# Fused decoder layer: attention scores beside mLSTM heads 4 to 11 instead of 6 to 13, the maxima's rows sent one by one, routing places in three parts

## The diff under test

The attention scores run beside heads 4 to 11, so that heads 12 to 15 have none beside them. The transposes of the maxima come beside head 12, behind the decay matmuls of head 14 instead of ahead of them. SyncE sends the high row as soon as it is written, and the low row after it; in the same way the high rows of `q_stack` are sent before the low part of q and k is ready. `place_rows` is cut into three functions, beside heads 1, 2 and 3; `place_shares` moves from head 9 to head 13, while ScalarE's exponential for it stays beside head 7.

```diff
-        FIRST_S, MAXIMA_AT = 6, 6 + H // 2
+        FIRST_S, MAXIMA_AT = 4, 4 + H // 2
         FIRST_NUM, FIRST_HID = 10, 13
-        RANKS_AT, PLACES_AT, SHARES_AT = 1, 3, 9
+        RANKS_AT, PLACES_AT, GAP_AT, SHARES_AT = 1, 1, 7, 13
...
             for row, part in enumerate(order):
+                if part is None:
+                    continue
...
                     wait(sp, qk_hi_done, b, 2)
+                    stack(sp, q_stack, qkT_hi, qkT_lo, None, q_in, ("hi", "hi", None))
                     wait(sp, qk_lo_done, b, 2)
-                    stack(sp, q_stack, qkT_hi, qkT_lo, None, q_in, Q_ROWS)
+                    stack(sp, q_stack, qkT_hi, qkT_lo, None, q_in, (None, None, "lo"))
 
                     wait(sp, m_hi_done, b, 1)
+                    sp.dma_start(q_stack[96:97, :, :].bitcast(F32), m_hi[:, :].bitcast(F32)).then_inc(m_in.sem, 16)
                     wait(sp, m_lo_done, b, 1)
-                    for row, src in ((96, m_hi), (97, m_lo)):
-                        sp.dma_start(q_stack[row:row + 1, :, :].bitcast(F32), src[:, :].bitcast(F32))\
-                            .then_inc(m_in.sem, 16)
+                    sp.dma_start(q_stack[97:98, :, :].bitcast(F32), m_lo[:, :].bitcast(F32)).then_inc(m_in.sem, 16)
...
-                        if h == SHARES_AT - 2 and w is not None:
+                        if h == GAP_AT and w is not None:
                             exp_gap()
...
                 def place_rows():
 
-                    step = Steps(dve, place_step, w)
+                    place_own()
+                    place_chosen()
+                    place_pairs()
+
+                step = Steps(dve, place_step, w) if w is not None else None
+
+                def place_own():
...
+                def place_chosen():
...
+                def place_pairs():
...
                             if w is not None and h == PLACES_AT:
-                                place_rows()
+                                place_own()
+                            if w is not None and h == PLACES_AT + 1:
+                                place_chosen()
+                            if w is not None and h == PLACES_AT + 2:
+                                place_pairs()
...
                             for k in scored_beside(h):
                                 s_mm(k)
-                            if h == MAXIMA_AT:
-                                transpose_maxima()
                         if h + 2 < H:
                             decay_mm(h + 2)
+                        if b is not None and h == MAXIMA_AT:
+                            transpose_maxima()
```

## The program it belongs to

```python
def _softmax_attention(x):           # 16 heads of 32, 4 KV heads, rotary on half of each head
    scores = jnp.einsum('bshd,bthd->bhst', q, k) * scale
    attn = jax.nn.softmax(scores, axis=-1)
    out = jnp.einsum('bhst,bthd->bshd', attn, v)
    return out.reshape(b, s, HIDDEN) @ Wo
...
def _mlstm_forward(q, k, v, ...):    # q = x after the first norm, k = v = the context, 16 heads
    log_D = log_fg + jnp.transpose(ig, (0, 1, 3, 2))
    max_log_D = jnp.max(log_D, axis=-1, keepdims=True)
    D = jnp.exp(log_D - max_log_D)
    C = qk * D
    normalizer = jnp.maximum(jnp.abs(C.sum(-1, keepdims=True)), jnp.exp(-max_log_D))
    h = jnp.einsum('bhst,bhtd->bhsd', C / (normalizer + EPS), vh)
    # ... then a layer norm of each head
...
def _moe(x):                         # 16 experts, the best 2 of each token, one shared expert
    _, topk_idx = jax.lax.top_k(logits + router_bias, TOPK)
    # ... gated SiLU experts, weighted by the softmax shares of the two
...
x = _layernorm(x + attention(x))
x = _layernorm(x + mlstm(x, ctx, ctx))
x = _layernorm(x + moe(x))
```

## The kernel as it stood

| | |
|---|---|
| time before, median of 3 | 2096.3 us (2095.43 to 2103.06) |
| the profiled execution | 2090.95 us, span 2089.3 us |
| granted TensorE clock, mean | 0.951 |
| TensorE matmul busy | 1871.2 us (90%) |
| VectorE busy | 1196.6 us (57%) |
| ScalarE busy | 650.3 us (31%) |
| GpSimd busy | 696.2 us (33%) |
| one turn of the loop, about | 105 us |

### Profiler output for the unedited kernel

One profiled execution on the slowest core, in us unless ns is written; L12 is line 12 of the kernel. 1 busy time (PEld: TensorE's weight loads), 2 busy tenths in 40 slices (PEclk: granted clock), 3 DMA queues, 4 the chain that ended last, 5 costly groups with the idle time before them and its releaser, 6 DMA issues. The chain is left out here.

```text
span 2089.3 us, 35576 instructions
## 1 busy us (share of the span) xinstructions
PE 1871.2 (90%) x11010; PEld 1185.8 (57%) x11011; DVE 1196.6 (57%) x2474; ACT 650.3 (31%) x1358; POOL 696.2 (33%) x754
## 2 busy tenths in 40 slices
PE   3879999999999999999999999998879999999990
PEld 2456575766657576665757666575644444444440
DVE  2567777766776776677777667776442222222225
ACT  1142433334243333424333342433302212222224
POOL 3124133332413333241333324133123444444430
PEclk8789999999999999999999999999979999999995
DMA  7153242344424234441423444142324666656549
GB/s 274 44 124 98 56 118 72 90 110 89 118 42 118 72 88 111 89 118 42 118 72 89 111 89 118 41 99 62 105 102 87 134 168 163 148 121 142 90 77 334
DMA packets 151843, 226.92 MB, mean 109 GB/s; under 512 B 32448, under 2 KB 107200, under 8 KB 149056
## 3 DMA queue, kind: packets, MB, share of 16 engines
q1 hardware_dynamic: 101616, 132.94, 24.6%
q0 software_dynamic: 38336, 92.38, 18.4%
q10 hardware_dynamic: 11792, 0.61, 0.4%
HBM read 94.70 MB, written 48.83 MB: 69 GB/s over the span
## 5 line engine op out<-in xcount | busy, mean ns | idle before, releaser
L1575 PE MATMUL ps<-ug_w,rowsT 128*128 x640 | 292.8, 601 | 8.1 <-SPq L1424 4.5
L1575 PEld LDWEIGHTS ps<-ug_w,rowsT 128*128 128x128 f32 x640 | 123.0, 193 | 163.7 <-issue 163.7
L1464 POOL DMA_INDIRECT sum_rows<-y_sb,pairs x80 | 127.3, 1591 | 248.6 <-DVE y_sb L1542 136.5
L869 DVE RECIPROCAL arden<-ps 128x256 f32<-128x256 f32 x64 | 112.5, 1758 | 140.2 <-PE ps L1321 136.6
L1064 PE MATMUL ps<-wqkv_sb,xT_sb 128*128 128x256 f32 (+1 forms) x512 | 172.3, 490 | 15.3 <-ACT maskr_sb L524 15.3
L1530 DVE SCALAR_TENSOR_TENSOR silu<-tanh,ps 128x256 f32<-128x256 f32 x80 | 33.7, 422 | 251.7 <-ACT tanh L1485 251.7
L961 DVE SCALAR_TENSOR_TENSOR weighted<-ps,decay 128x384 f32<-128x384 f32 x256 | 139.2, 553 | 66.4 <-PE ps L1190 50.4
L851 DVE TENSOR_REDUCE smax<-ps 128x2 f32<-128x512 f32 x256 | 164.0, 682 | 16.5 <-PE ps L1247 16.5
L476 POOL DMA_INDIRECT routed_ids<-pair_w,pos_w x64 | 64.0, 1000 | 324.7 <-DVE pair_w L747 288.1
L641 ACT ACTIVATE probs<-ps 128x1024 f32<-128x1024 f32 x128 | 130.8, 1024 | 114.8 <-PE ps L1298 114.8
L620 ACT ACTIVATE decay<-ps,g_col 128x256 f32<-128x256 f32 x256 | 121.3, 474 | 137.5 <-PE ps L1173 90.8
(11 more groups left out here) (253 smaller groups left out, 3835.0 us busy)
## 6 DMA issues: line engine op xcount, KB each, us to landing
q_stack<-qkT_hi SPq DMA_DIRECT2D x128, 128.0 KB, 3.8
mk_stack<-ctxT_hi SPq DMA_DIRECT2D x128, 128.0 KB, 5.1
mq_stack<-qkT_hi SPq DMA_DIRECT2D x128, 128.0 KB, 2.4
ug_w<-in_expert_ug SPq DMA_DIRECT2D x16, 1024.0 KB, 5.3
xT_sb<-in_xT SPq DMA_DIRECT2D x16, 512.0 KB, 3.3
x_sb<-in_x POOLq DMA_DIRECT2D x16, 512.0 KB, 3.8
ctxT_sb<-in_ctxT POOLq DMA_DIRECT2D x16, 512.0 KB, 3.6
q_stack<-qkT_lo SPq DMA_DIRECT2D x64, 128.0 KB, 4.3
```

Of the source, the lines that this page charges most:

```text
L1464: pool.indirect_dma_start(out=sum_dram, out_offset=bass.IndirectOffsetOnAxis(ap=tables.pairs[:, m, 0:1], axis=0), in_=y_sb[:, m % W, :], i ...
L1575: ins = nc.tensor.matmul(ps[:, 2 + k % 2, :], rowsT[:, k % 2, c, :], ug_w[:, bass.ds(slot, 1), c, :].rearrange("p o n -> p (o n)"), start= ...
```

## Forecast, written ahead of the run

TensorE was taken to bound the first part; 1.2 us of waiting plus 1.1 us of clock gives 2.3 us a turn, about 34 us over 15 turns with heads. Predicted 2064 us, between 2042 and 2090.

## On the chip

New time over old: 0.984, so faster.

The changed kernel takes 2061.6 us (median, 2061.2 to 2063.2) against 2095.9 us before: ratio 0.984, with a 95% interval of 0.982 to 0.987. The profiled execution took 2061.48 us, with a span of 2059.9 us (2089.3 before) and a mean granted clock of 0.957 (0.951 before). TensorE is busy for 1864.3 us (1871.2 before).

What follows compares the result with a forecast made beforehand.

Steps and rivals of the forecast that it cites:

- the maxima sooner, so the rows land in time: Ahead of the transposed scores: maxima two heads sooner and high row sent at once land rows about when TensorE ends the last heads.
- 1.2 us less waiting in each turn: TensorE's 1.76 us wait for m_lo ahead of the transposed scores shrinks by about 1.2 us in each of 15 turns.
- the prediction's own limit: First product with the values, behind ScalarE's denT copy: some 1.5 us sooner at best, less an estimated 0.5 us in the heads.
- 1.1 us from the clock in each turn: Behind the m_lo wait: the lowered clock costs 1.7 us; a shorter gap keeps it up in two turns of three.
- The way to the other side: Early heads: TensorE waits for VectorE's unbroken queue, last heads end 2 us later, m_lo wait moves; about 2110 us, slower 0.06.

## Review

### Why the prediction was right in its time and incomplete in its cause

The prediction said 2064 us; the kernel takes 2061.6 us against 2095.9 us before. The profiled execution of the kernel before was 4.9 us under that median (2090.95 us), so the traces account for 29.4 us of the 34.2 us.

**Main cause.** The change gains because two moves meet: the maxima are made two heads sooner, and the shares are computed behind them, so that GpSimd's four routing scatters follow the two small DMAs that bring the maxima's rows into `q_stack`. With the first move alone the rows are sent 1.0 us behind the scatters and land late. TensorE's wait for these rows goes from 28.1 to 3.3 us over the run, and the clock fall behind it goes too; of the 2.0 us by which a turn is shorter, each is about half. The scores' move alone loses time, and so does the whole change with either of the two moves undone; the shares' move alone on the kernel before was not run:

| scores beside heads | shares beside head | rest | waits for the low row | time | ratio to before |
|---|---|---|---|---|---|
| 6 to 13 | 9 | before | 28.1 us | 2095.9 us | 1 |
| 4 to 11 | 9 | before | 34.0 us | 2106.3 us | 1.006 (1.004 to 1.008) |
| 4 to 11 | 13 | before | 4.0 us | 2067.0 us | 0.988 (0.985 to 0.991) |
| 6 to 13 | 13 | changed | 44.9 us | 2129.1 us | 1.017 (1.014 to 1.020) |
| 4 to 11 | 9 | changed | 31.8 us | 2099.0 us | 1.004 (1.002 to 1.006) |
| 4 to 11 | 13 | changed | 3.3 us | 2061.6 us | 0.984 (0.982 to 0.987) |

The "rest" is the placement in three parts, the rows and the high part of `q_stack` sent singly, and the place of the maxima's transposes. Each ratio is to the kernel before as timed beside that run (medians of 2095.9, 2095.5 and 2094.2 us).

**Step: the maxima sooner, so the rows land in time.** The prediction gave this to the two heads and to sending the high row at once, and left out the scatters altogether; this is the step that was incomplete. In turns in which the clock stays up, the maxima are transposed 1.2 us sooner (23.55 us behind the first product of mLSTM head 0 before, 22.37 us after). With the scores alone moved, the rows are sent 1.0 us behind the last scatter instead of 4.9 us, take a median of 4.2 us to land instead of 2.3 us, and the kernel is 0.6% slower than before. That the shares' place decides is shown by moving it alone, in both directions (34.0 to 4.0 us of waits, and 3.3 to 31.8 us). With the scatters behind the rows, the low row lands in a median of 2.2 us (in the changed kernel with the placement made whole again).

How the scatters hold up the rows was not varied in a run, but the packets in the traces show a part of it. In ten turns of the kernel with the scores alone moved, 15 of the 16 packets of the high row start within 1.5 us of its issue, and the sixteenth starts only when an 8 KB packet of the queue "instruction" ends, 1.7 to 2.8 us behind the issue. That packet takes 1.7 to 2.6 us there, and the low row lands in 3.6 to 5.7 us. In two more turns the scatters are as near, but the first such packet takes 0.6 and 1.2 us, and the low row lands in 2.8 and 2.4 us. With both moves on the kernel before, such packets meet the rows too, but take 0.3 to 0.6 us. So what delays the rows in most turns is a slow packet of another queue; that the scatters make it slow is argued from these times, not shown. It is not the only way, since in one turn with scatters and without such a packet the low row took 6.4 us.

The Trainium skill, "DMA: Bandwidth & Descriptors", section "Queues, rings and completion order", says that the DMA engines serve the queues in turn, a packet at a time, and that a completion increment lands only after every earlier write of the same DMA engine, across its queues. The sixteenth packet that starts as the 8 KB packet ends agrees with the first, and the turn in which the low row took 6.4 us would agree with the second; no run here tells them apart.

**Step: 1.2 us less waiting in each turn.** The estimate was a wait of 1.76 us and a gain of up to 1.5 us for the first product with the values, less some 0.5 us lost in the heads. The turns in which the clock never falls became 1.0 us shorter (89.6 to 89.7 us before, 88.4 to 88.7 us after). In one turn compared in both traces, the first product starts 1.60 us sooner, with the clock part in it, and the last head's products start 0.5 us later, counted from the first product of head 0 (25.66 us before, 26.18 us after). So this term was about 0.2 us too high. The 1.2 us fit 1.76 us less 0.5 us, but the 1.76 us count in the first turn, which has no heads and waits 3.8 us. The other 15 turns wait 1.62 us each ((28.1 - 3.8) / 15), and the prediction's own limit, 1.5 us less 0.5 us, is what came.

**Step: 1.1 us from the clock in each turn.** The size was nearly right: average turns are 2.0 us shorter, of which 1.0 us is not in the undisturbed ones. The cause was right too. With 11 idle matmuls put into the wait of the kernel before, the scores start no sooner, the transposes behind the wait run at the high clock in all turns, and the kernel takes 2074.7 us, 0.991 of before (0.989 to 0.994). But the way was another. The prediction took the 1.7 us that the clock costs in one turn for every turn, and let two thirds of it come back. By the granted clock it fell behind this wait in 10 of 15 turns before and in none after, so all of it came back, in two thirds of the turns. That this again gives 1.1 us a turn is in part luck. A part was lost again, since the clock still falls elsewhere. In 6 of 15 turns after, the scoring is 0.5 to 3.0 us longer than in the others; before, it is 1.1 to 2.0 us longer in 4 of 15. The scoring of one such turn of the changed kernel, at a granted clock of 0.76:

```profile
477.00:498.00 21.00, 20.42 (x156) 15.01 (x156) 15.79 (x33) 8.45 (x23) 0.00 (x0) 0.76 0.00 0
```

The Trainium skill, "TensorE: Matmul & The Clock Gate", section "What's actually happening", says that the clock gate follows how busy TensorE has been of late; the filler run agrees, since nothing but TensorE's activity was changed in it.

**The way to the other side: VectorE's queue at the early heads.** The prediction's strongest case against itself was that VectorE's placement and scores form one unbroken queue, that TensorE waits for it at the early heads, and that the last heads end 2 us later in each turn. The queue is there: TensorE waits 1.09 us for the weights of head 3 ahead of the first scores in nearly every turn, 15.2 us in all. But it pushes the last heads back by 0.5 us and not by 2 us. The scoring that follows starts 1.56 us sooner than before (6.06 us instead of 7.62 us behind the first product of head 0), and it then holds TensorE and VectorE busy for 14.91 and 13.69 of 15.90 us. Cutting the placement does help. With it whole behind head 3, the scoring starts at 4.71 us but ends no sooner (22.37 us in both), and the changed kernel takes 2073.0 us, 11 us more, with undisturbed turns of the same length and a clock fall behind the longer wait (1.36 us) in 8 of 15 turns. How much of the 11 us the cut is always worth stays open. The kernel before with both moves, so with the placement whole and the rows sent together, took 2067.0 us, and its interval overlaps those of both. What the cut and the single sends add to the two moves is thus not resolved by these runs.

### What to carry to other kernels

A small DMA on the critical path should be placed by what other engines send just ahead of it: if its producer is moved sooner, check which transfers it now runs into, and move those behind it in the same step. Look at the packets of the queue "instruction" too, which no line of the kernel issues. Where TensorE must wait for a short while in each turn of a loop, price the wait with the clock behind it. In this kernel the clock was worth as much as the wait, and matmuls whose result nobody reads brought 21 us with the wait left in place. A parted change should be tried whole and in parts: here the kernel loses time when either of two parts is left out, and gains with both.

### What the runs showed of the hardware that was not expected

Two DMAs of 16 KB each were issued by SyncE behind four small scatters of GpSimd. The second took a median of 2.3 us to land where the first was sent 4.9 us behind the last scatter in most turns, and 4.2 and 4.4 us where that was 1.0 and 0.7 us.

An 8 KB packet of the queue "instruction" held up one of the 16 packets of such a DMA until it ended. In a turn with two such packets of 2.3 us the low row landed in 4.9 us, in a turn with one of 0.6 us in 2.8 us, both with the last scatter 1.0 us ahead.

The granted clock fell to half behind idle stretches of only 1.5 us in an otherwise busy TensorE (1.51 us, then 0.69 and 0.52 in the two stretches behind it), and not behind every one: in 10 of 15 turns before. A stretch of 3.0 us with TensorE busy for 0.21 us was followed by 4.1 us at 1.00 in a turn of the kernel with only the scores moved:

```profile
887.90:890.90 3.00, 0.21 (x8) 0.00 (x0) 0.00 (x0) 0.86 (x2) 0.78 (x1) 1.00 0.24 30
890.90:895.00 4.10, 4.08 (x46) 2.97 (x50) 0.00 (x0) 3.27 (x6) 0.00 (x0) 1.00 1.05 261
```

Whether a given short wait costs the clock is therefore not read off its length alone; here it takes the average over the turns.
